# First attention: causal bars by GpSimd instead of bf16 products, heads copied after the lookup tanh

### What is the reference?

```python
term1 = jnp.where(future, 0.0, jnp.einsum('bhid,bhjd->bhij', qc_s, vu))
lookahead = jax.nn.sigmoid(jnp.einsum('bhid,bhjd->bhij', qu_s, ku))
lookahead = jnp.where(future, lookahead, 0.0)
Su = jnp.einsum('bhij,bhkj->bhik', term1, lookahead)
Sc = jnp.einsum('bhid,bhjd->bhij', qc_s, kc)
scores = Sc - jax.nn.silu(Su)
scores = jnp.where(future, neg, scores)
attn = jax.nn.softmax(scores, axis=-1)
out = jnp.einsum('bhij,bhjd->bhid', attn, vc)
out = out.transpose(0, 2, 1, 3).reshape(b, n, h * d)
return out @ W_out
```

### What does the change do?

The bar tile becomes fp32 and holds the full value in place of half of it. TensorE's four bar products of a step (two a head) are gone. GpSimd adds the tile to the two corner blocks of the gated product, one operation of 2 x 128 columns for each head, after VectorE has made it. VectorE waits for that addition where it waited for its own gate. ScalarE copies the heads of step n-3 after the two lookup tanh of step n-1, and no longer ahead of them.

```diff
--- before.py
+++ after.py
@@ -288,7 +288,7 @@
         qkv = ph.sb("qkv", [P, 2, 3, 2, SEQ])
         causal = ph.sb("causal", [P, TRI])
         ahead = ph.sb("ahead", [P, TRI])
-        bar16 = ph.sb("bar16", [P, P], BF16)
+        bars = ph.sb("bars", [P, P])
         th_look, th_su = ph.sb("th_look", [P, 2, TRI]), ph.sb("th_su", [P, 2, TRI])
         look, term = ph.sb("look", [P, 2, TRI]), ph.sb("term", [P, 2, TRI])
         gated, minus = ph.sb("gated", [P, 2, TRI]), ph.sb("minus", [P, 2, TRI])
@@ -304,8 +304,8 @@
         look_mm, term_mm, score_mm, su_mm, turned, out_mm, y_mm = (
             ph.sem(x) for x in ("look_mm", "term_mm", "score_mm", "su_mm", "turned", "out_mm", "y_mm"))
         th_look_ok, th_su_ok, exp_ok, heads_ok = (ph.sem(x) for x in ("th_look_ok", "th_su_ok", "exp_ok", "heads_ok"))
-        look_ok, term_ok, gated_ok, minus_ok, inv_ok, prob_ok, probT_ok, added = (
-            ph.sem(x) for x in ("look_ok", "term_ok", "gated_ok", "minus_ok", "inv_ok", "prob_ok", "probT_ok", "added"))
+        look_ok, term_ok, gated_ok, barred, minus_ok, inv_ok, prob_ok, probT_ok, added = (
+            ph.sem(x) for x in ("look_ok", "term_ok", "gated_ok", "barred", "minus_ok", "inv_ok", "prob_ok", "probT_ok", "added"))
         w_dram = W_qkv.rearrange("c (j q) -> c j q", j=6)
         QU, KU, VU, QC, KC, VC = range(6)
 
@@ -330,7 +330,7 @@
             def _(pool):
                 nc.gpsimd.memset(causal[:], 1.0).then_inc(masks0, 1)
                 nc.gpsimd.memset(ahead[:], -0.25).then_inc(masks0, 1)
-                nc.gpsimd.memset(bar16[:], 0.0).then_inc(masks0, 1)
+                nc.gpsimd.memset(bars[:], 0.0).then_inc(masks0, 1)
                 pool.wait_ge(masks0, 3)
                 for at in (0, 2 * P):
                     nc.gpsimd.affine_select(out=causal[:, at:at + P], in_=causal[:, at:at + P], compare_op=ALU.is_ge,
@@ -338,8 +338,10 @@
                     nc.gpsimd.affine_select(out=ahead[:, at:at + P], in_=ahead[:, at:at + P], compare_op=ALU.is_gt,
                                             fill=0.0, base=0, pattern=[[-1, P]], channel_multiplier=1).then_inc(masks, 1)
 
-                nc.gpsimd.affine_select(out=bar16[:], in_=bar16[:], compare_op=ALU.is_ge, fill=NEG / 2,
+                nc.gpsimd.affine_select(out=bars[:], in_=bars[:], compare_op=ALU.is_ge, fill=NEG,
                                         base=0, pattern=[[-1, P]], channel_multiplier=1).then_inc(masks, 1)
+
+                pool.wait_ge(masks, 5)
 
                 def stage(n, k):
                     reached(pool, projected, 3 * (n - 1))
@@ -351,6 +353,13 @@
                         ins = nc.gpsimd.tensor_tensor(prob[:, h, a:b], prob[:, h, a:b],
                                                       inv[:, h, t:t + 1].broadcast_to([P, b - a]), ALU.mult)
                     ins.then_inc(prob_ok, 1)
+
+                def bar(n, h):
+
+                    pool.wait_ge(gated_ok, 2 * n + h + 1)
+                    corners = gated[:, h, :].rearrange("p (b c) -> p b c", c=P)[:, 0:3:2, :]
+                    nc.gpsimd.tensor_tensor(corners, corners, bars[:].unsqueeze(1).broadcast_to([P, 2, P]), ALU.add
+                                            ).then_inc(barred, 1)
 
                 def body(n, k):
                     q, a, o = (live(n - lag, STEPS) for lag in range(3))
@@ -359,6 +368,8 @@
                     if o:
                         normalise(n - 2, 1)
                     if a:
+                        bar(n - 1, 0)
+                        bar(n - 1, 1)
                         normalise(n - 1, 0)
                 skewed(pool, STEPS, 2, body)
 
@@ -412,10 +423,8 @@
                     pe.wait_ge(term_ok, 2 * n + h + 1)
                     T, L, su = term[:, h, :], look[:, h, :], look_su[:, h, :]
                     nc.tensor.matmul(su[:, P:TRI], T[:, SEQ:TRI], L[:, P:TRI], start=True, stop=False)
-                    nc.tensor.matmul(su[:, P:SEQ], T[:, P:SEQ], L[:, 0:P], start=False, stop=False)
-                    nc.tensor.matmul(su[:, SEQ:TRI], sh.ident16[:], bar16[:], start=False, stop=True)
-                    nc.tensor.matmul(su[:, 0:P], T[:, 0:P], L[:, 0:P], start=True, stop=False)
-                    nc.tensor.matmul(su[:, 0:P], sh.ident16[:], bar16[:], start=False, stop=True).then_inc(su_mm, 1)
+                    nc.tensor.matmul(su[:, P:SEQ], T[:, P:SEQ], L[:, 0:P], start=False, stop=True)
+                    nc.tensor.matmul(su[:, 0:P], T[:, 0:P], L[:, 0:P], start=True, stop=True).then_inc(su_mm, 1)
 
                 def turn(n, h):
                     pe.wait_ge(prob_ok, 2 * n + h + 1)
@@ -508,11 +517,11 @@
                     q, a, o, y = (live(n - lag, STEPS) for lag in range(4))
                     if o:
                         exps(n - 2, 1)
-                    if y:
-                        heads(n - 3)
                     if a:
                         tanh_look(n - 1, 0)
                         tanh_look(n - 1, 1)
+                    if y:
+                        heads(n - 3)
                     if q:
                         keep(n, k, 0)
                     if a:
@@ -549,7 +558,7 @@
 
                 def may_lower(n, h):
 
-                    dve.wait_ge(gated_ok, 2 * n + h + 1)
+                    dve.wait_ge(barred, 2 * n + h + 1)
                     dve.wait_ge(score_mm, 2 * n + h + 1)
                     reached(dve, exp_ok, 2 * (2 * n + h - 1))
 
```

### What did one profiled run look like?

How to read it: one execution, slowest core, us unless ns; L and a number is a source line. 1 busy time by engine, 2 the same in 40 slices (tenths; PEclk the granted TensorE clock), 3 DMA queues, 4 the chain that set the end, 5 groups by cost and what they waited for, 6 DMA issues and landing times. The chain is left out here.

```text
span 4121.3 us, 83593 instructions
## 1 busy us (share of the span) xinstructions
PE 3149.4 (76%) x22976; PEld 2492.7 (60%) x22976; DVE 2605.9 (63%) x7114; ACT 1844.7 (45%) x5281; POOL 1376.2 (33%) x2136
## 2 busy tenths in 40 slices
PE   6999999999995457999996375788886695443177
PEld 5888888888884345777775362555554473332156
DVE  5666666666664255666665154677775455999954
ACT  4555555555552124555553132566665343211123
POOL 2222222222222743444442760444443050000133
PEclk9999999999995679999997598899998797666588
DMA  8200000000001320000001320101111121000003
GB/s 137 34 1 4 4 0 4 4 0 4 4 0 47 90 70 9 5 3 3 5 7 35 91 82 0 31 25 37 32 32 27 42 62 27 0 0 0 0 21 92
DMA packets 159467, 110.47 MB, mean 27 GB/s; under 512 B 24624, under 2 KB 148800, under 8 KB 159104
## 3 DMA queue, kind: packets, MB, share of 16 engines
q1 hardware_dynamic: 145408, 81.46, 8.8%
q0 software_dynamic: 13184, 27.19, 1.9%
q10 hardware_dynamic: 768, 0.53, 0.1%
HBM read 45.86 MB, written 43.87 MB: 22 GB/s over the span
## 5 line engine op out<-in xcount | busy, mean ns | idle before, releaser
L351 POOL TENSOR_TENSOR aa_prob<-aa_prob,aa_inv 128x128 f32<-128x128 f32 (+1 forms) x512 | 248.5, 506 | 919.7 <-DVE aa_inv L567 919.7
L374 PE MATMUL aa_proj<-aa_xs,aa_w 128*128 128x256 f32 x1280 | 362.6, 398 | 13.7 <-DMA aa_w<-in_L_attn_a_W_qkv 12.3
L663 POOL TENSOR_TENSOR ab_prob<-ab_prob,ab_inv 128x128 f32<-128x128 f32 (+1 forms) x512 | 248.2, 506 | 334.4 <-DVE ab_inv L819 327.4
L787 ACT ACTIVATE ab_prob<-ab_ps_score,ab_low 128x128 f32<-128x128 f32 (+1 forms) x512 | 211.5, 424 | 303.6 <-PE ab_ps_turn L721 301.6
L482 ACT ACTIVATE aa_qkv<-aa_proj 128x512 f32<-128x512 f32 x384 | 229.3, 597 | 259.3 <-PE aa_proj L374 198.8
L1792 POOL TENSOR_TENSOR lm_sq<-lm_comp 128x512 f32<-128x512 f32 x128 | 161.2, 1259 | 268.3 <-DVE lm_comp L1958 255.8
L2261 PE MATMUL dr_bank<-da_rT,da_spread 128*128 (+1 forms) x256 | 95.6, 462 | 199.1 <-ACT dr_RW L2278 196.0
L374 PEld LDWEIGHTS aa_proj<-aa_xs,aa_w 128*128 128x128 f32 x1280 | 214.1, 191 | 45.9 <-issue 13.8
L540 DVE SCALAR_TENSOR_TENSOR aa_look<-aa_th_look,aa_ahead 128x384 f32<-128x384 f32 x256 | 183.0, 715 | 88.6 <-ACT aa_th_look L488 88.6
L813 DVE TENSOR_REDUCE ab_low<-ab_ps_score 128x1 f32<-128x128 f32 (+1 forms) x512 | 147.5, 351 | 140.2 <-PE ab_ps_score L714 140.2
L270 PE MATMUL n_turned<-ident,XN 128*128 128x128 f32 x256 | 55.1, 367 | 236.5 <-DVE XN L252 236.4
(11 more groups left out here) (520 smaller groups left out, 9467.2 us busy)
## 6 DMA issues: line engine op xcount, KB each, us to landing
rt_pairs<-rt_empty SPq DMA_DIRECT2D x2, 4615.0 KB, 43.9
lm_feat<-la_qk SPq DMA_DIRECT2D x64, 128.0 KB
rt_slots<-rt_empty SPq DMA_DIRECT2D x2, 2515.5 KB, 45.0
fa_xin<-rt_back SPq DMA_DIRECT2D x8, 512.0 KB, 7.2
fb_xin<-rt_back SPq DMA_DIRECT2D x8, 512.0 KB, 7.2
lm_staged<-la_stack SPq DMA_DIRECT2D x32, 128.0 KB, 2.2
lm_feat<-la_qk SPq DMA_DIRECT2D x256, 8.0 KB
XN<-rt_back SPq DMA_DIRECT2D x8, 512.0 KB, 5.9
```

Of the source, the lines that this page charges most:

```text
L351: ins = nc.gpsimd.tensor_tensor(prob[:, h, a:b], prob[:, h, a:b], inv[:, h, t:t + 1].broadcast_to([P, b - a]), ALU.mult)
L374: ins = nc.tensor.matmul(proj[:, i * SEQ:(i + 1) * SEQ], w[:, m, :], xs[:, k, :], start=True, stop=True)
L663: ins = nc.gpsimd.tensor_tensor(prob[:, h, a:b], prob[:, h, a:b], inv[:, h, t:t + 1].broadcast_to([P, b - a]), ALU.mult)
L787: nc.scalar.activation(prob[:, h, a:b], ps_score[:, h, a:b], ACT.Exp, bias=low[:, h, t:t + 1], accum_out=total[:, h, t:t + 1]).then_inc(ex ...
```

### How long did it take before?

| | |
|---|---|
| median of the runs | 4124.23 us |
| profiled execution, span | 4121.3 us |
| TensorE products busy | 3149.4 us, 76% |
| VectorE busy | 2605.9 us, 63% |
| ScalarE busy | 1844.7 us, 45% |
| GpSimd busy | 1376.2 us, 33% |
| TensorE busy from 100 to 1300 us | 1150.33 of 1200 us |
| VectorE, ScalarE, GpSimd busy there | 784.59, 689.89, 279.89 us |
| granted clock there | 0.98 of full speed |

### Did it help?

Run time went up by 2.6%.

The changed kernel takes 4233.49 us (median of four runs, 4232.83 to 4235.91), the kernel before 4127.76 us in the runs beside it (4118.46 to 4131.91): ratio 1.0256, 95% interval 1.024 to 1.0273. That is slower by 105.7 us. The forecast had the direction, with 4170 us, but its range of 4110 to 4210 did not hold the time.

What follows compares the result with a forecast made beforehand. It took TensorE's own work and a ring through ScalarE and VectorE as close limits; 0.9 less 0.5 to 0.6 gave 0.3 to 0.45 us a step, 40 to 58 us over 128 steps: 4170 us, range 4110 to 4210.

Steps and rivals of the forecast that it cites:

- the slack behind the minimum: After the second minimum in each first-attention step: exponentials had 0.35 us of slack, TensorE's next score products 0.26 us.
- a ring through ScalarE and VectorE: First attention, 9.34 us a step: a limit close to TensorE's own work; TensorE waits 0.30 us a step for masked terms.
- the minimum's delay: Second row minimum of a first-attention step: ends some 0.9 us later, eased by 0.5 to 0.6 us.
- the moved copy: ScalarE's copy of the heads, placed after the lookup tanh: takes 0.26 us off ScalarE's branch each step.
- 1150 of 1200 us: TensorE's busy time from 100 to 1300 us, read as nearly bounding the first attention.
- two bar products: TensorE's bf16 products, four removed a step: two cost 0.1 to 0.2 us, so a step saves 0.2 to 0.4 us.
- The prediction's strongest case for the other side: First attention: additions and handovers hide in slack, TensorE alone sets the step, 0.6 us saved, 4050 us; faster given 0.17.
- 0.5 to 0.6 us longer twice, 1.1 in all: VectorE's two waits a step for GpSimd's additions: how much they lengthen the first attention's ring.
- 0.3 to 0.45 us forecast: Net loss per first-attention step, 0.9 less 0.5 to 0.6 us; 40 to 58 us over 128 steps.
- The 0.61: Length in us of each 256-wide GpSimd addition, two a step, taken from the widest like operation.
- The handovers: Two passes between VectorE and GpSimd around each addition, estimated at 0.1 us each.
- the 0.16: VectorE's existing wait in us between gate and minimum, before the change.

### Why was the prediction right in direction and wrong in size?

**The main cause.** GpSimd's two additions a step stand in a ring that sets the step: gated product, bar, minimum, score products of the next step, turn of the probabilities, lookup sum, tanh, gated product. VectorE stands still until each addition is done. With the additions written into a tile that nobody waits for (the scores lose their bar, GpSimd does the same work), the kernel took 4049.91 us in place of 4233.49: the waiting costs 183.6 us, down to where TensorE's own products set the step. With each addition preceded by a second one it took 4403.41 us in one run, 170 us more, near the 174 us that two extra 0.68 us a step make over 128 steps. So while the ring sets the step, a microsecond of addition is a microsecond of step.

**The balance of the two parts.** With the bars moved to GpSimd and ScalarE's copy of the heads left where it was, the kernel took 4270.01 us, 141 us slower than the kernel before at 4128.96. The copy moved alone made it 4088.84 us, 40 us faster. Both together are 106 us slower.

**Right: a ring, and the slack behind the minimum.** The prediction said that TensorE's own work and a ring through ScalarE and VectorE lie close together, and that the minimum's delay would be eased by 0.5 to 0.6 us by slack and by the moved copy. TensorE was in fact nearer its limit than the 1150 of 1200 us that it read, a stretch that runs past the end of the stage: 197.03 of 200 us inside it. From the end of the second minimum to the turn the trace had 3.56 us before and 3.03 after: 0.53 us were given back, TensorE's score products following the minimum after 0.06 us. It also said that two bar products cost 0.1 to 0.2 us. The removed products gave the ring 0.12 us for the one head that lies in it, where the sum had put 0.2, and all four are worth 0.30 us a step where TensorE sets the time (4088.84 against 4049.91 us, two kernels without the wait, one with the bar products and one without). The prediction's strongest case for the other side, the additions hidden and TensorE alone setting the step, at 4050 us, had the right price (4049.91 us with nobody waiting), but its condition did not hold.

**Wrong: the length of the stop.** The step that failed was the term "0.5 to 0.6 us longer twice, 1.1 in all" for VectorE's two waits. From gate to VectorE's next operation it grew from 0.84 to 1.59 us and from 0.71 to 1.50, 1.54 in all, and the whole arc from the first gate to the second minimum from 3.62 to 5.12 (what else lies in it became 0.04 shorter). The sum then reads 1.50 - 0.12 - 0.53 = 0.85 us, which is the step's 9.34 to 10.19, in place of the 0.3 to 0.45 us forecast (0.9 less 0.5 to 0.6, which is 0.3 to 0.4). Three pieces make up the 0.44 us by which the two waits were put too short:

- The addition took 0.725 us, not 0.61, 0.23 us for the two. The 0.61 came from the normalisation, as wide but with a broadcast column as its second operand. With the bars read as one column (zeros, so without the bar), the addition took 0.612 us and the kernel 4203.69 us, 29.8 us less. The page before had a better row, GpSimd's product of a full 512-wide tile with itself, 1259 ns (the first number is its busy time in all):

```profile
L1792 POOL TENSOR_TENSOR lm_sq<-lm_comp 128x512 f32<-128x512 f32 x128 | 161.2, 1259 | 268.3 <-DVE lm_comp L1958 255.8
```

With an estimated 0.19 us that does not grow (from the 399 and 612 ns of 128 and 256 wide normalisations) that gives (1259 - 186) / 512 x 256 + 186 = 722 ns. The Trainium skill, GPSIMD Engine Reference, section 2.1, says that the two inputs share a read port and cost about 2.5 cycles an element together; at the 1.2 GHz of its section 1 that is an estimated 533 ns for 256 elements, 0.72 us with the 0.19. By that rule, the trace agrees for two full operands (0.725 us); with the column it has less, 0.612 us.

- The handovers took 0.31 and 0.24 us an addition rather than 0.2, 0.15 us for the two; no row stood behind the 0.2. They were 0.09 from the gate's end to GpSimd's start, 0.22 and 0.15 from GpSimd's end to VectorE.
- VectorE already waited 0.16 us behind the second gate and 0.29 behind the first, of which the prediction read the 0.16 alone. Its own 0.61 + 0.2 less these make 0.65 and 0.52, 1.17 in all, and it wrote 1.1: the last 0.07.

With the addition cut to eight elements and the waits kept, the kernel took 4105.75 us, 56 us over the one in which nobody waits: the stop itself, two handovers and a 0.2 us operation, is 56 of the 183.6 us.

**Too small: the moved copy.** It was put at 0.26 us, the time between the two starts on ScalarE. Alone it gave 0.31 us a step, and it stopped there since TensorE then sets the step (busy for 199.22 of 200 us). Beside the bars it was worth 36.5 us, 0.29 us a step. With the copy ahead of the tanh, VectorE started its first masked lookup after GpSimd had begun the second, 256-wide operation of its normalisation, and the lookup took 0.89 us in the kernel before and 1.02 us with the bars added. With the copy behind, it started during GpSimd's first, 128-wide operation and took 0.59 and 0.72 us. So the traces have the branch shorter by 0.26 us and by another 0.30; no run took one of the two without the other. This the prediction did not see.

**What is argued not to be the cause.** TensorE's wait for the added output is the largest of its waits, 85.7 us from 150 to 1350 us. But TensorE meets it ahead of the score products, which wait another 0.28 us for the minimum, so it does not seem to lie on the ring. When the second additions stretched it from 0.70 to 1.4 us a time, the step grew by the additions' length and no more. No run took that wait away by itself.

### What carries over to other kernels?

Work moved off a busy engine costs its full length if the new place is in the ring that sets the step: here four products worth 0.30 us of TensorE a step were traded for 1.54 us more of VectorE standing still. A wait placed ahead of an operation that does not need it, as the first head's is ahead of a 0.56 us copy, leaves that operation's time unused; no run tried the other order. Price a stop at another engine as the operation with its real operands (two full ones, not a column) plus both handovers, less the wait it replaces, and multiply by how often the ring passes through it. Take ring slack from a trace only together with the operations that will move against each other.

### What did the runs show of the hardware?

- GpSimd on fp32, 128 partitions: 256 elements with two full operands 725 ns, with one full operand and a column 612 ns, 8 elements 198 ns. Two in a row started 0.68 us apart, their records of 0.73 us overlapping by 0.05.
- VectorE's 384-wide operation with two SBUF operands took 0.54 us alone, 0.59 or 0.72 where it started during GpSimd's 128-wide operation, and 0.89 or 1.02 where it started 0.14 us or at once after the start of the 256-wide one. In all four traces it ended 0.41 to 0.42 us after the GpSimd operation that was under way (701.09 against 700.68, 711.63 against 711.22, 706.12 against 705.71, 707.48 against 707.07). GpSimd's pair took 0.97 us undisturbed and 1.28 where VectorE's operation came between its two. The Trainium skill, SBUF — State Buffer, section "SBUF: two separate sides", says that a VectorE operation with two SBUF inputs and a GpSimd operation that reads SBUF exclude each other for a whole instruction and that the later one blocks. By that rule, the trace agrees: the later one is stretched and the one ahead keeps its length. Of VectorE's 0.54 us, though, only 0.41 came after GpSimd's end, so some 0.13 us (an estimate, the difference of the two) ran beside it.
- Two bf16 products of 128 columns set between fp32 products took 0.15 us of TensorE, at a granted clock of 1.00 (0.30 us a step for four, from 38.9 us over 128 steps), although each shows 0.22 us in the records. The starts around them say the same: four fp32 products with the two take 0.61 us (700.36 to 700.97, before), without them 0.44 (705.18 to 705.62, after).
